# Identity products in TensorE's waits, in three serial stretches of a fused tokenizer, attention and expert kernel

## The edit

A new step "warm" is TensorE's alone: six products of the 128x128 bf16 identity with itself repeated four times, so 512 columns each, into bank 4 in ORDER_FIRST and bank 0 elsewhere. Nothing reads them. It is placed 7 times in ORDER_FIRST, 10 times in ORDER_START and 6 times in ORDER_END; a place n means ahead of the n-th element of the list that it is placed in. Everything else on every engine stays in its order; VectorE's copy of the identity now signals a semaphore.

```diff
+WARM = 6
...
-ORDER_FIRST = [[("fold", 0)]] + TOK_X + place(TOK_HEAD + TOK_TAIL, (WEIGHTS, WEIGHTS_AT))
-ORDER_START = A1 + place(X_END + HEADS, (TOK_X + TOK_HEAD + TOK_TAIL, START_AT))
+FIRST_WARM_AT = [1, 2, 3, 4, 5, 6, 7]
+START_WARM_AT = [3, 4, 6, 6, 7, 9, 10, 11, 12, 13]
+MID_WARM_AT = [1, 3, 4, 5, 6, 7]
+def warm(places):
+    return [[("warm", n)] for n in range(len(places))], places
+ORDER_FIRST = [[("fold", 0)]] + TOK_X + place(TOK_HEAD + TOK_TAIL, (WEIGHTS, WEIGHTS_AT), warm(FIRST_WARM_AT))
+ORDER_START = A1 + place(X_END + HEADS, (TOK_X + TOK_HEAD + TOK_TAIL, START_AT), warm(START_WARM_AT))
...
-ORDER_END = A2 + Y_MID + MOE + MOE_END
+ORDER_END = A2 + place(Y_MID, warm(MID_WARM_AT)) + MOE + MOE_END
...
+                    def warm_up(n):
+                        if is_first and n == 0:
+                            pe.wait_ge(s_identb, 1)
+                        if not is_first:
+                            pe.wait_ge(s_red, plan.scores)
+                        for _ in range(WARM):
+                            nc.tensor.matmul(bank[4 if is_first else 0][:, :].rearrange("p (n q) -> p n q", q=P), identb[:, :],
+                                             identb[:, :].unsqueeze(1).to_broadcast([P, 4, P]), start=True, stop=True)
...
-                        nc.vector.tensor_copy(identb[:, :], ident)
+                        nc.vector.tensor_copy(identb[:, :], ident).then_inc(s_identb, 1)
```

More of the change, by code:

```diff
@@ L405, in program @@
         s_sc, s_red, s_st, s_exp, s_used = (sem(n) for n in ("s_sc", "s_red", "s_st", "s_exp", "s_used"))
-        s_masks = sem("s_masks")
+        s_masks, s_identb = sem("s_masks"), sem("s_identb")
         s_relb, s_relt, s_relq = (sem(n) for n in ("s_relb", "s_relt", "s_relq"))
@@ L770, in _ @@
                     steps = {
-                        "fold": fold, "wv": fold_values, "wt": weights, "w2": w2_weights, "X1": X1, "relq": relative_bias,
+                        "fold": fold, "warm": warm_up, "wv": fold_values, "wt": weights, "w2": w2_weights, "X1": X1, "relq": relative_bias,
                         "tok": tok, "tokT": tokT, "stack1": stack1, "stack2": stack2, "S1": S1, "T1": T1, "E1": E1, "V1": V1,
```

## The program it belongs to

```python
h = _L0_tok_ref(x, W)                        # patches of 16, rfft, product with W
h = jnp.concatenate([h, txt], axis=1)        # 1056 tokens of 64 channels, batch of 4
h = h + _L0_attn_ref(_layernorm(h), ...)     # one head of 64, softmax(q k^T + rel_bias) * scale, projection, layer norm
h = h + _L0_ffn_ref(_layernorm(h), ...)      # RMS norm, 4 causal heads of 16, RMS norm, router, 8 experts of 170
# an expert: silu(flat @ w1[e].T) * (flat @ w3[e].T) @ w2[e].T, weighted by the top two of the router
```

## The kernel as it stood

| what | before |
|---|---|
| time, median of 3 runs | 895.94 us (895.61 to 900.25) |
| the profiled execution's own time | 900.84 us |
| its span in the trace | 899.1 us |
| TensorE products busy | 677.9 us (75%) |
| TensorE weight loads busy | 473.8 us (53%) |
| VectorE busy | 515.6 us (57%) |
| ScalarE busy | 350.6 us (39%) |
| GpSimd busy | 137.4 us (15%) |
| mean granted clock | 0.866 |

### Profiler output for the unedited kernel

One profiled execution on the slowest core, in us unless ns is written; L12 is line 12 of the kernel. 1 busy time (PEld: TensorE's weight loads), 2 busy tenths in 40 slices (PEclk: granted clock), 3 DMA queues, 4 the chain that ended last, 5 costly groups with the idle time before them and its releaser, 6 DMA issues. The chain is left out here.

```text
span 899.1 us, 17762 instructions
## 1 busy us (share of the span) xinstructions
PE 677.9 (75%) x6975; PEld 473.8 (53%) x6991; DVE 515.6 (57%) x1240; ACT 350.6 (39%) x823; POOL 137.4 (15%) x251
## 2 busy tenths in 40 slices
PE   6647972587997588587997688687997587875596
PEld 6325641345665376345665377445665375453276
DVE  0553435475544768475544768665545877753566
ACT  0223323535633345345532434345643351454331
POOL 4130025000103231000112231000113310001100
PEclk9957995579999889879997788869997899798699
DMA  9405000050000000320000000000000000000000
GB/s 174 85 0 96 2 1 1 3 94 1 2 1 1 1 1 1 66 45 1 2 1 1 1 1 1 13 2 2 1 3 1 1 1 13 1 1 2 1 1 13
DMA packets 23848, 14.40 MB, mean 16 GB/s; under 512 B 14426, under 2 KB 23642, under 8 KB 23770
## 3 DMA queue, kind: packets, MB, share of 16 engines
q1 hardware_dynamic: 16426, 10.86, 6.6%
q10 hardware_dynamic: 7344, 2.42, 1.7%
HBM read 12.19 MB, written 1.09 MB: 15 GB/s over the span
## 5 line engine op out<-in xcount | busy, mean ns | idle before, releaser
L1299 DVE TENSOR_REDUCE pmax<-bank 128x1 f32<-128x512 f32 (+14 forms) x288 | 152.4, 537 | 121.7 <-PE bank L674 56.4
L922 ACT ACTIVATE pt<-bank 128x512 f32<-128x512 f32 (+4 forms) x328 | 141.2, 462 | 114.8 <-PE bank L640 39.5
L746 PE MATMUL bank<-ht_m,wt_hi 128*128 128x384 bf16 (+3 forms) x264 | 90.4, 349 | 38.4 <-DVE hid L1461 38.1
L764 PE MATMUL bank<-w2s,hid 128*128 128x128 f32 (+4 forms) x792 | 107.0, 280 | 4.5 <-DVE hid L1461 4.4
L764 PEld LDWEIGHTS bank<-w2s,hid 128*128 128x128 f32 (+2 forms) x792 | 102.6, 192 | 11.0 <-DVE hid L1461 5.9
L963 ACT ACTIVATE silu<-bank 128x384 f32<-128x384 f32 (+2 forms) x132 | 60.8, 463 | 113.7 <-PE bank L747 112.9
L671 PE MATMUL bank<-fk,fq 128*32 128x352 bf16 (+6 forms) x232 | 87.5, 382 | 22.6 <-PEq L1492 10.5
L1461 DVE TENSOR_TENSOR hid<-bank,silu 128x384 f32<-128x384 f32 (+2 forms) x132 | 67.1, 520 | 45.7 <-ACT silu L963 44.7
L747 PE MATMUL bank<-ht_m,wt_lo 128*128 128x384 bf16 (+3 forms) x264 | 89.3, 345 | 0.0
L692 PE MATMUL bank<-fqm,fk 128*128 128x128 bf16 (+1 forms) x720 | 69.8, 214 | 21.3 <-ACT pt L922 19.2
L692 PEld LDWEIGHTS bank<-fqm,fk 128*128 128x128 bf16 x720 | 44.4, 99 | 57.9 <-issue 47.0
(11 more groups left out here) (241 smaller groups left out, 1246.9 us busy)
## 6 DMA issues: line engine op xcount, KB each, us to landing
xs<-in_x SPq DMA_DIRECT2D x8, 1024.0 KB, 11.0
hid<-in_w ACTq DMA_DIRECT2D x4, 320.0 KB
out_dram<-res SPq DMA_DIRECT2D x4, 192.0 KB, 2.3
pt<-bias_ext SPq DMA_DIRECT2D x1, 576.0 KB, 7.4
pt<-in_w ACTq DMA_DIRECT2D x1, 340.0 KB, 12.5
hid<-in_tok_w SPq DMA_DIRECT2D x1, 288.0 KB
out_dram<-res SPq DMA_DIRECT2D x4, 64.0 KB, 1.7
const<-in_const ACTq DMA_DIRECT2D x1, 244.5 KB, 3.1
```

What stands on the lines that cost most here:

```text
L746: nc.tensor.matmul(dst, wt(wt_hi, first + c, r), ht_m[:, a:z], start=True, stop=False)
L764: last = nc.tensor.matmul(dst[0:w, C * e0:C * (e0 + ne)], hid[0:r, t % 2, c, q0:q0 + w], w2s[0:r, C * blk:C * (blk + ne)], start=(c == 0), ...
L922: nc.scalar.activation(pt[0:kw, g % PT_RING, 0:m * w], bank[2 + g % 2][0:kw, 0:m * w], ACT.Exp, scale=scale_).then_inc(s_exp, 1)
L1299: nc.vector.tensor_reduce(parts[:, n:n + 1], bank[g % 2][0:w, 0:cols[1] - cols[0]], AX.X, ALU.max).then_inc(s_red, 1)
```

## On the chip

The edit cost 0.88% of the run time.

The changed kernel takes 906.88 us (median of 16 runs, 899.1 to 910.37) against 897.92 us of the kernel before (median of 16 runs, 894.72 to 901.13): the ratio is 1.0088, with a 95% interval of 1.0066 to 1.011. The two profiled executions have spans of 906.4 and 899.1 us, 7.3 us apart.

A forecast was written before the change was run, and what follows sets the result against it. TensorE was taken not to be the bound in the three stretches, waiting for VectorE and GpSimd and returning at half clock. Set-up +1, second pass's tail -1 and last batch +1 gave +1 us: 897 us, range 888 to 904.

The forecast's parts named there:

- The price of a step: Any added step of six 512-column products: estimated 2.6 us at half clock, 1.3 us at full clock.
- Set-up, forecast +1 us: Before the first scores: added steps delay transposes and projections, full clock gives some 5 us back; sum +1 us.
- some 5 us: Set-up: time given back by full clock from the step ahead of the norm's transposes into the first scores.
- End of the second pass, forecast -1 us: Three steps free in the wait around 150 to 155 us, two more cost 1 to 2, clock returns 2 to 3.
- The return of 2 to 3 us: End of second pass: full clock for only part of the half-clock time until about 190 us, worth 2 to 3 us.
- Last batch, forecast +1 us: Three steps free in the 8.04 us wait; router steps delay expert products 2 to 3 us; full clock returns about 1+1.
- The rival, that the clock holds through all of them and gives 886 us: All three stretches: full clock holds, returns outweigh 8 us of added products, 886 us; faster by over 0.5% had chance 0.30.

## Afterwards

### Why the prediction was wrong

The prediction said 897 us, no change; measured were 906.88 us against 897.92 (ratio 1.0088, 1.0066 to 1.011). The main cause is that steps of six products were put ahead of work that was already due on TensorE, which executes in order: with only seven of the 23 steps, five in the set-up and two at the end of the second pass, the kernel took 906.11 us against 899.32 (ratio 1.0078, 1.0051 to 1.0105), the whole loss. With all 23 steps but 64 columns in each product in place of 512 it took 899.54 us against 897.4 (ratio 1.0014, 0.9989 to 1.0039), so it is the length of the products that costs. Of two more such steps, around the last batch's router, the time came back, as told below.

- **The price of a step** (2.6 us at half clock, 1.3 at full) was right: in the kernel after a step at half clock shifts what follows by 2.54 us (57.73 to 60.27) and one at full clock by 1.29 us (62.99 to 64.28).
- **Set-up, forecast +1 us: this is the step that failed.** The costs came near the forecast: 1.96 us at the first bias product (1 forecast, and by two steps, not one), 2.54 ahead of the norm's transposes (2.5 forecast), and two steps of 1.29 and 1.30 us between the projections (2 to 3 forecast). The return of "some 5 us" did not come: from the first bias product to the first score of the next pass these three steps are 5.13 us long and the delay grew by 3.35, so at most 1.8 us came back. The clock was full from about 62 to 73 us, but there the steps end in waits for VectorE and ScalarE (0.53, 1.46 and 1.17 us of idle time in TensorE), and it was 0.50 again from 75 us, ahead of the dense scores that would have used it. So TensorE's busy time at half clock was counted as if it were the bound. With the set-up's steps alone the kernel took 3.7 us more (ratio 1.0041, 1.0018 to 1.0064).
- **End of the second pass, forecast -1 us: also failed.** The three steps in the wait cost nothing, as forecast (delay 5.66 us ahead of them, 5.67 behind). Five more steps of this pass, around the third token product and ahead of the second attention's norm, were not priced in the forecast; they cost next to nothing (5.31 us of delay at the first score, 5.66 behind them). The other two were sized at 1 to 2 us, and the delay grew by 2.97 us (5.67 at the transposes of the second attention's operands, 8.64 at the first score of the next pass). The return of 2 to 3 us was at most about half a microsecond: between the two steps a stretch at 0.70 of full clock, from 170 to 175 us, brought the delay from 7.25 to 6.77 us. With the second pass's steps alone the kernel took 4.2 us more (ratio 1.0047, 1.002 to 1.0075).
- **Last batch, forecast +1 us (2 to 3 us of cost, 2 of return).** The return was right, the cost depended on the clock. In the full change the expert products began 0.64 us later, as the steps around the router ran at full clock; with these six steps alone they began 2.43 us later, as the clock there was 0.58 and 0.76. The first 44 expert products took 11.84 and 11.45 us in the two kernels against 13.78 before, and 13.14 to 14.01 us in four others without these steps: 1.9 to 2.3 us came back. The time with these six steps alone, ratio 0.9985 (0.9962 to 1.0008), fits a sum of nothing.
- **The rival, that the clock holds through all of them and gives 886 us,** fell. Even with the waits of the second pass filled to within 1.60 us and no step ahead of due work, the clock was back at 0.50 by 160 us, and the kernel took 896.63 us against 899.32 (ratio 0.9979, 0.9953 to 1.0004).

The sum by the trace of the full change: +1.88 us up to the first bias product, +3.35 up to the first score, +2.98 at the end of the second pass, -1.71 in the last part, and the rest, 0.8 us, in the stretches between: 7.3 us. The last part takes 73.2 to 75.0 us in kernels that are alike there, so the -1.71 is in part scatter.

The clock itself did what was asked of it: it rose while only unread products ran, from 0.50 before to 1.00 at 155 to 160 us. The Trainium skill says the same ("TensorE: Matmul & The Clock Gate", What's actually happening): "the default state is throttled, and activity releases the throttle", and this trace agrees. The same page of the Trainium skill (Why this matters for your kernels) advises against idle gaps between bursts of products; here that advice bought 1.26 us in the one stretch where the gap was filled. In that kernel the clock fell to 0.80 (155 to 160 us) and then 0.50 (160 to 165 us) behind the filled gap, with no idle time longer than 1.60 us ahead of the fall, while TensorE was busy for 2.65 and 3.45 of 5 us.

### What to carry to other kernels

An unread filler product on an engine that works in order is free only if what follows it in the program isn't ready before it ends. Check in the timeline, for every place, that the next real instruction starts behind an idle time longer than the filler at half clock, and that no other engine waits for the work between filler and wait. Then ask what is dense enough behind the wait to use the clock: transposes and small projections that wait for evacuations give little back, and the clock is gone before the next dense stretch. Here only the expert products, which follow the filler at once and keep TensorE busy, gave back what the filler had cost.

### What the runs showed of the hardware

- The granted clock can be at half while TensorE is wholly busy. Busy time by stretch of the kernel after, in the last batch's middle:

```profile
834.00:838.00 4.00, 2.31 (x32) 1.41 (x30) 0.98 (x2) 1.68 (x3) 0.00 (x0) 0.95 0.02 4
838.00:842.00 4.00, 4.00 (x12) 1.47 (x12) 1.69 (x5) 0.68 (x1) 2.76 (x2) 0.62 0.00 0
```

  From 838 to 842 us it ran added products without a pause, at 0.62 of full clock on average, after four microseconds in which it was busy for 2.31. What decides whether it falls isn't shown: in the set-up the kernel after has 0.61 from 38 to 42 us (busy for 4.00 us, after 2.23 of 4), and the kernel with only the set-up's steps, with the same instructions there, has 1.00 (busy for 4.00 us, after 2.29 of 4).
- The place of the falls moves between executions of the same instructions. In the kernel with only the second pass's steps the set-up is as in the kernel before, yet its 16 weight transposes took 3.85 us against 2.22, and the stretch from the third token product to the first bias product took 1.17 us longer (18.08 against 16.91). The kernel before itself ran from 894.53 to 903.55 us in 31 runs, at mean clocks of 0.860 to 0.876, with the slowest run at the lowest clock. A change of 1 us has to be read from its own stretch, not from the time, and from more than one trace where the stretch's clock moves.
